# Spreading the first B row with TensorE, ScalarE's function tables loaded by hand, and a new order of units

**Trace summary.** One profiled execution on the slowest core, in us unless ns is written; L12 is line 12 of the kernel. 1 busy time (PEld: TensorE's weight loads), 2 busy tenths in 40 slices (PEclk: granted clock), 3 DMA queues, 4 the chain that ended last, 5 costly groups with the idle time before them and its releaser, 6 DMA issues.

```text
span 350.5 us, 4895 instructions; the slowest of 8 cores (344.1 to 350.5 us)
## 1 busy us (share of the span) xinstructions
PE 299.2 (85%) x1770; PEld 220.4 (63%) x1770; DVE 225.5 (64%) x394; ACT 180.6 (52%) x359; POOL 84.0 (24%) x71
## 2 busy tenths in 40 slices
PE   2694397653789989998899997999999999999996
PEld 2562264221346745556568674878778888789996
DVE  2545989999899999996753335871671053645651
ACT  1128456882557857415430637458843317764840
POOL 0170446653655855340201102000002020000000
PEclk9999589997899999999679999699999999888888
DMA  7912579631323260400000000011322000024200
GB/s 196 285 72 82 210 210 140 230 112 40 96 66 95 74 187 6 157 2 0 2 0 0 1 2 2 0 36 55 97 65 67 2 0 1 5 86 158 62 33 25
DMA packets 11587, 25.93 MB, mean 74 GB/s; under 512 B 1896, under 2 KB 4116, under 8 KB 11564
## 3 DMA queue, kind: packets, MB, share of 16 engines
q1 hardware_dynamic: 11352, 25.51, 25.9%
q10 hardware_dynamic: 212, 0.12, 0.1%
HBM read 25.12 MB, written 0.51 MB: 73 GB/s over the span
## 4 chain that ended last, share of the span: by engine, by line
PE 63%; DVE 22%; DMA 4%; issue 4%; ACT 3%; POOL 2%; SPq 1%; DVEq 0%; ACTq 0%; POOLq 0%
PE P L552 14%; DVE ring L1208 10%; PE P L622 6%; PE P L560 6%; PE P L561 5%; DVE P L1199 5%; PE P L768 3%; PE P L793 3%; PE P L792 3%; PE P L791 2%; DMA pT<-in_patches 2%; PE P L769 2%; PE P L770 2%; PE P L772 2%; PE P L771 2%
## 5 line engine op out<-in xcount | busy, mean ns | idle before, releaser
L622 PE MATMUL P<-ring,ident 128*128 128x462 f32 (+1 forms) x128 | 56.2, 569 | 22.7 <-POOL ring L1345 22.7
L1208 DVE TENSOR_TENSOR_SCAN ring<-abar,P 128x852 f32<-128x852 f32 x32 | 61.7, 1927 | 2.0 <-issue 1.2
L622 PEld LDWEIGHTS P<-ring,ident 128*128 128x128 f32 x128 | 23.6, 199 | 44.6 <-POOL ring L1345 31.3
L801 ACT ACTIVATE abar<-dt,negA 128x282 f32<-128x282 f32 x96 | 43.0, 520 | 10.1 <-DVE ring L1208 9.9
L801 ACT ACTIVATE ge<-P,vec 128x282 f32<-128x282 f32 x48 | 23.5, 498 | 41.1 <-PE P L772 40.9
L1345 POOL TENSOR_TENSOR ring<-ring,bc_early 128x846 f32<-128x846 f32 x16 | 29.3, 1829 | 31.8 <-DVE P L1199 31.8
L1345 POOL TENSOR_TENSOR ring<-ring,bc 128x846 f32<-128x846 f32 x16 | 29.3, 1834 | 28.5 <-DVE P L1199 26.4
L801 ACT ACT_TABLE_LOAD x19 | 24.4, 1283 | 8.2 <-DVE cxT L1277 4.6
L1320 POOL TENSOR_TENSOR sm<-sm,half 128x6 f32<-128x6 f32 (+1 forms) x8 | 9.5, 1187 | 70.6 <-DVE sm L1006 32.0
L552 PE MATMUL P<-ew,ge 128*128 128x192 f32 (+1 forms) x144 | 25.9, 331 | 0.0
L552 PEld LDWEIGHTS P<-ew,ge 128*128 128x128 f32 (+1 forms) x144 | 20.5, 162 | 3.9 <-issue 1.2
(11 more groups left out here) (198 smaller groups left out, 669.5 us busy)
## 6 DMA issues: line engine op xcount, KB each, us to landing
ew<-in_ew SPq DMA_DIRECT2D x6, 768.0 KB, 5.5
bc_early<-state_rows SPq DMA_DIRECT2D x16, 282.0 KB, 4.2
bc<-state_rows SPq DMA_DIRECT2D x16, 282.0 KB, 4.6
ew<-in_ew SPq DMA_DIRECT2D x6, 576.0 KB, 5.3
w_mw<-in_mw SPq DMA_DIRECT2D x1, 768.0 KB
pT<-in_cw SPq DMA_DIRECT2D x2, 288.0 KB, 3.7
w_mw<-in_mw SPq DMA_DIRECT2D x1, 576.0 KB
w_wgf<-in_wgf SPq DMA_DIRECT2D x1, 512.0 KB, 6.8
```

Source lines behind the costliest of these rows:

```text
L622: last = mm(P[:, bank + i, 0:MD * GB * (cols.stop - cols.start)], ident[:, :], h[:, :, cols], start=(k == 0), stop=(k == S - 1))
L801: return nc.scalar.activation(out_, in_, func, **kw)
L1208: T.tensor_tensor_scan(ring[:, j % NRING, :], abar[:, j % NABAR, :], bx_in_psum(), 0.0, ALU.mult, ALU.add).then_inc(s_h.sem, 1)
```

**Old kernel.**

| | before |
|---|---|
| median of 3 runs | 350.06 us (349.25 to 350.61) |
| profiled execution, its own time | 352.31 us |
| span of its slowest core (cores 344.1 to 350.5) | 350.5 us |
| TensorE busy (PE) / weight loads (PEld) | 299.2 us, 85% / 220.4 us, 63% |
| VectorE (DVE) | 225.5 us, 64% |
| ScalarE (ACT) | 180.6 us, 52% |
| GpSimd (POOL) | 84.0 us, 24% |
| table loads on ScalarE | 19 of 1283 ns, 24.4 us |
| mean granted TensorE clock, this core | 0.925 |

**Task.**

```python
h = concat([conv_patches(x) + pos, txt], axis=1)            # 32 x 141 x 192
# block 1, on layernorm(h)
z = (hn @ W_in.T) * sigmoid(hn @ W_gate.T)                  # 384 features
dt_in, Bm, Cm = split(z @ W_xproj.T, [96, 112])             # 96 + 16 + 16
dt = softplus(dt_in @ W_dt.T + b_dt)
A_bar = exp(dt[..., None] * -exp(A_log))                    # 16 states
Bx = (dt * z)[..., None] * Bm[:, :, None, :]
h_s = scan(h_t = A_bar_t * h_(t-1) + Bx_t)                  # along the tokens
y = sum_s(h_s * Cm) + D_skip * z
x = residual + y @ W_out.T
x = x + (silu(f @ W_gate_ffn.T) * (f @ W_up.T)) @ W_down.T  # f = rmsnorm(x)
# block 2, on layernorm of the sum: 12 heads of softmax attention,
# a dense gelu MLP, then 4 experts (gelu MLP 192-768-192), the top 2 of them weighted by a softmax
```

**Change tried.** Three things are changed.

1. The row of B of group A's first state no longer comes to the first bx through DRAM. A new unit b0 on TensorE multiplies a column of the identity, repeated 128 times, with `xd`, which puts row 96 of `xd` on all partitions of PSUM bank 1; the first bx reads it there. GpSimd's first hc now waits itself for the broadcast transfer (it needs the row of C).
2. ScalarE's tables are loaded by hand. `table_plan` walks through ScalarE's order, keeps one table as long as it holds every function that is wanted, and has the next one loaded straight after the last user of the one before.
3. All four orders are new. In the parts quoted below, B's three z stand together on TensorE, ScalarE's first three A.dec stand ahead of B.z, VectorE's B.dtend stands between an A.rec and an A.bx (it stood between an A.bx and an A.rec), and A's experts and B's attention are dealt out in longer runs.

```diff
-BANKS = {"conv": 1, "tr": 2, "z": 2, "xp": 1, "dt": 1, "sum_s": 2, "wout": 1, "gu": 2, "dn": 1, "qp": 1, "qk": 1, "v": 1,
+BANKS = {"conv": 1, "tr": 2, "z": 2, "xp": 1, "b0": 1, "dt": 1, "sum_s": 2, "wout": 1, "gu": 2, "dn": 1, "qp": 1, "qk": 1, "v": 1,
...
             return self.sums[g], []
+        if kind == "b0":
+            return BXB - 1, []
         ring = kind in ("sum_s", "gate", "cbt", "b2", "e1", "eo") or (kind == "tr" and k == 4)
...
 ORDER = {
     PE_: in_order(
-        "A.conv B.conv A.tr A.z*3 B.tr A.xp A.dt*3 B.z A.sum_s B.z A.sum_s B.z A.sum_s*2 B.xp A.sum_s*2 B.dt*2 "
-        "A.sum_s B.dt A.sum_s*9 A.wout*3 B.sum_s*2 A.tr B.sum_s A.gu*2 B.sum_s A.gu*2 B.sum_s A.dn*3 B.sum_s*3 "
-        "A.tr B.sum_s A.qp A.v A.qp A.qk*2 A.v A.qk*3 A.qp A.qk*2 B.sum_s A.qk*3 B.sum_s A.qk*2 A.v A.S*2 B.sum_s "
-        "A.S B.sum_s A.S A.v B.sum_s A.mt A.S*2 B.sum_s A.pl A.S B.sum_s A.S2*2 A.S B.wout A.S2 A.mt B.wout A.S2 "
-        "A.pl A.ctx B.wout A.S2*4 A.sum A.ctx B.tr A.sum B.gu*4 A.ow*2 B.dn A.ow B.dn A.tr B.dn A.m1*5 B.tr A.m1 "
-        "B.qp A.m2 B.qk A.m2 B.qk A.m2 B.qk B.qp B.qk B.qp B.qk*5 B.v B.qk*3 A.tr B.S*4 A.gate A.e1 B.S A.e1 B.v "
-        "A.e1 B.mt B.S A.e1 A.cbt B.S B.pl A.e1 B.S A.b2 A.e1 A.b2 B.v B.mt A.e1 B.S2 A.e1 A.b2 B.v A.eo B.S2 "
-        "A.e1 B.S2 A.e1 B.S2 A.e1 B.pl B.ctx B.S2 A.e1 B.sum A.eo B.S2 A.eo B.S2*2 A.eo B.ctx A.e1 B.sum A.eo*2 "
-        "B.ow*3 A.e1 B.tr A.e1*2 B.m1 A.e1 B.m1*5 A.e1 B.m2 A.e1 B.m2 A.e1 B.m2 A.e1 A.eo A.e1 A.eo A.e1 B.tr "
-        "A.e1 A.eo B.gate B.e1*2 A.eo B.e1*2 A.eo B.e1 A.eo B.e1 B.cbt B.e1 B.b2 B.e1 B.b2 B.e1 B.b2 B.e1 B.eo "
-        "B.e1 B.eo B.e1 B.eo B.e1*2 B.eo B.e1*2 B.eo B.e1 B.eo B.e1*5 B.eo B.e1 B.eo B.e1 B.eo*4"),
+        "A.conv B.conv A.tr A.z*3 B.tr A.xp A.dt*3 A.b0 B.z*3 A.sum_s*6 B.xp B.dt*3 A.sum_s*10 A.wout*3 B.sum_s*2 "
+        "A.tr B.sum_s A.gu*4 B.sum_s*2 A.dn*3 B.sum_s*3 A.tr B.sum_s A.qp*3 A.v B.sum_s A.v*2 A.qk*12 A.S*2 "
+        "B.sum_s A.v A.S*2 B.sum_s A.S B.sum_s*2 A.mt A.S*2 B.sum_s A.S A.pl B.sum_s A.mt A.S2 A.pl A.S2*2 "
+        "B.wout*2 A.S2 B.wout A.ctx A.S2*4 A.sum A.ctx B.tr A.sum B.gu*4 A.ow*3 B.dn*2 A.tr B.dn A.m1*6 B.tr A.m2 "
+        "B.qp*3 A.m2*2 B.qk*8 B.v B.qk*4 A.tr B.S B.v*3 A.gate B.S*2 A.e1*5 B.S*2 A.e1*3 B.S*2 A.e1*2 B.mt A.cbt "
+        "B.S B.pl A.b2*2 B.mt A.b2 B.S2*2 A.eo B.S2*2 A.e1 B.pl B.ctx B.S2 A.e1 B.S2 A.e1 B.S2*2 A.eo B.sum B.ctx "
+        "A.eo*2 B.sum A.e1 A.eo A.e1*2 B.ow*3 A.eo B.tr A.e1*2 B.m1*6 A.e1*2 B.m2*2 A.e1 B.m2 A.e1*3 A.eo*2 B.tr "
+        "A.eo B.gate A.eo*2 B.e1*6 B.cbt A.eo B.b2*3 B.e1*6 B.eo*2 B.e1 B.eo B.e1*5 B.eo*2 B.e1*2 B.eo*2 B.e1*4 "
+        "B.eo*5"),
     ACT_: in_order(
-        "A.tr A.z*3 B.tr A.xp A.dt*2 A.dtend A.dec B.z A.dec*3 B.z B.acc A.dec B.z A.dec*3 B.acc A.dec B.xp B.dt "
-        "A.dec*2 B.dt A.dec B.dt A.dec B.dtend A.dec B.acc A.dec*2 B.dec*2 A.setup B.dec*2 A.wout B.dec A.wout*2 "
-        "B.dec A.scale1 A.tr B.dec A.gu*2 B.dec A.gu*2 B.dec A.dn B.dec A.dn*2 B.dec*2 A.tr B.dec A.qp B.dec A.v "
-        "A.qp A.qk A.v A.qk*5 A.qp A.qk B.dec A.qk*5 A.v B.dec A.v A.mt A.S2*2 A.w1 A.S2 A.mt A.S2 A.ctx A.S2*4 "
-        "A.ctx B.tr B.gu*4 A.tr A.m1*5 B.tr A.m1 B.qp B.qk A.w1 B.qk*2 B.qp B.qk B.qp B.qk*6 B.v B.qk*2 A.tr A.e1 "
-        "A.gate B.v B.mt A.e1*4 B.mt B.v A.e1*3 B.S2 B.v B.S2*3 A.e1*2 B.ctx A.e1*2 B.S2*2 A.w1 B.S2*2 A.w1 B.ctx "
-        "A.e1*2 B.tr A.e1*2 B.m1 A.e1 B.m1*5 A.e1*6 B.tr A.e1 B.e1 B.w2 B.e1*2 B.gate B.e1*6 B.w2 B.e1*2 B.w1 "
-        "B.e1*4 B.w1 B.e1*2 B.w2 B.e1*6 B.w2 B.e1"),
+        "A.tr A.z*3 B.tr A.xp A.dt*2 A.dtend A.dec*3 B.z*2 B.acc A.dec B.z A.dec*2 B.acc A.dec*4 B.acc B.xp A.dec "
+        "B.dt*3 B.dtend A.dec*5 B.dec*5 A.wout*3 A.setup A.scale1 B.dec A.tr B.dec A.gu*2 B.dec A.gu*2 B.dec "
+        "A.dn*3 B.dec*3 A.tr B.dec A.qp*3 B.dec*2 A.v*3 A.qk*12 B.dec A.v A.mt*2 A.S2*3 A.w1 A.S2 A.ctx A.S2*4 "
+        "A.ctx B.tr B.gu*4 A.tr A.m1*2 A.w1 A.m1*4 B.tr B.qp*3 B.qk*8 B.v B.qk*4 A.tr B.v*3 A.e1*5 A.gate A.e1*4 "
+        "B.mt A.e1 B.mt A.w1 B.S2*4 B.ctx B.S2*4 A.e1*3 B.ctx A.w1 A.e1*3 B.tr A.e1*2 B.m1*6 A.e1*2 B.w2*2 A.e1*4 "
+        "B.tr B.gate B.e1*9 B.w1 B.e1*3 B.w1 B.e1*6 B.w2 B.e1*3 B.w2 B.e1*3"),
     DVE_: in_order(
-        "A.conv A.norm A.scale B.conv B.norm A.z B.scale A.z*2 A.x1 B.x1 A.neg A.dt*2 A.dtend A.bx A.rec A.bx "
-        "A.rec A.bx B.z A.rec A.bx A.rec A.bx B.z A.rec A.bx A.rec B.z A.bx A.rec A.bx A.rec A.bx A.rec A.bx "
-        "A.rec A.bx A.rec A.bx A.rec A.bx A.rec A.bx B.dtend A.rec A.bx A.rec A.bx A.rec B.bx B.rec B.bx A.y "
-        "B.rec B.bx B.rec A.norm B.bx B.rec B.bx B.rec B.bx B.rec A.gu B.bx A.gu B.rec B.bx A.gu*2 B.rec B.bx "
-        "B.rec B.bx A.norm B.rec A.scale B.bx B.rec B.bx A.qp B.rec A.qp B.bx B.rec B.bx A.qp B.rec B.bx B.rec "
-        "A.S*3 B.bx A.S B.rec A.S*2 A.pl A.S B.y A.S B.wout*2 A.w1 A.pl B.wout B.norm B.scale A.sum*2 B.gu*2 A.x3 "
-        "B.gu*2 B.dn A.ow*3 B.dn*2 B.norm B.scale B.qp A.m2*2 A.w1 A.m2 A.norm B.qp*2 A.scale B.S*2 A.xs B.S*2 "
-        "A.gate B.S A.top B.S A.cbt B.S B.pl B.S B.x3 A.b2*3 B.pl A.eo B.sum A.w1 A.eo*3 A.w1 B.sum B.ow A.eo*2 "
-        "B.ow*2 B.m2*3 B.norm A.eo B.scale A.eo B.xs A.eo B.gate A.eo B.gl*3 B.top B.w2 A.eo*2 B.gl B.cbt B.gl*2 "
-        "B.b2*3 B.gl*2 B.w2 B.gl*3 B.eo B.w1 B.eo B.gl B.eo B.gl B.eo B.gl*2 B.w1 B.eo*2 B.gl*2 B.w2 B.gl*4 B.eo "
-        "B.gl*2 B.eo B.w2 B.gl B.eo*4"),
+        "A.conv A.norm A.scale B.conv B.norm A.z B.scale A.z*2 A.x1 B.x1 A.dt A.neg A.dt A.dtend A.bx A.rec A.bx "
+        "B.z A.rec A.bx A.rec A.bx A.rec A.bx A.rec B.z*2 A.bx A.rec A.bx A.rec A.bx A.rec A.bx A.rec A.bx A.rec "
+        "A.bx A.rec A.bx A.rec B.dtend A.bx A.rec A.bx A.rec A.bx A.rec A.bx A.rec B.bx B.rec B.bx A.y B.rec B.bx "
+        "B.rec A.norm B.bx B.rec B.bx B.rec B.bx A.gu B.rec A.gu B.bx B.rec B.bx A.gu*2 B.rec B.bx B.rec B.bx "
+        "A.norm B.rec A.scale B.bx B.rec B.bx B.rec B.bx A.qp*3 B.rec B.bx B.rec B.bx A.S*2 B.rec A.S*2 B.bx A.S "
+        "B.rec A.S*3 A.pl B.y A.pl B.wout*3 B.norm A.w1 B.scale A.sum*2 B.gu*2 A.x3 B.gu*2 A.ow*3 B.dn*3 B.norm "
+        "B.scale A.m2 B.qp*3 A.m2*2 A.norm A.scale B.S A.w1 A.xs A.gate B.S*4 A.top B.S*2 A.cbt B.S B.pl A.b2 "
+        "A.eo A.b2 A.w1 B.pl A.b2 B.sum A.eo*3 B.sum B.x3 A.w1 B.ow*3 A.eo*2 B.m2*3 B.norm B.scale A.eo*2 B.w2 "
+        "B.gate B.xs A.eo*3 B.top B.cbt B.gl*3 A.eo B.gl*3 B.b2*3 B.w1 B.gl*3 B.eo*3 B.gl*2 B.w2 B.gl*4 B.w1 "
+        "B.eo*2 B.w2 B.gl*3 B.eo*2 B.gl*3 B.w2 B.gl*2 B.eo B.gl B.eo*4"),
     POOL_: in_order(
-        "A.norm B.norm A.acc A.hc*16 B.hc*2 A.norm B.hc*4 A.h0w B.hc*2 A.norm B.hc*8 B.norm B.h0w A.x5 B.norm "
-        "A.norm A.h1x B.x5 B.norm B.h1x")}
+        "A.norm B.norm A.acc A.hc*16 B.hc*2 A.norm B.hc*2 A.h0w B.hc*5 A.norm B.hc*7 B.h0w B.norm A.x5 B.norm "
+        "A.norm A.h1x B.x5 B.h1x B.norm")}
 PLACES = place_banks()
+TABLES = {"exp_and_others": {"exp", "tanh"}, "natural_log_exp_and_others": {"exp", "ln"}, "silu_and_others": {"silu", "tanh"},
+          "gelu_and_others": {"gelu", "tanh"}}
+USES = {"z": {"tanh"}, "dtend": {"exp", "ln"}, "dec": {"exp"}, "gu": {"silu"}, "S2": {"exp"}, "m1": {"gelu"}, "gate": {"exp"},
+        "e1": {"gelu"}}
+
+
+def table_plan(order):
+
+    users = [i for i, (kind, _, _) in enumerate(order) if kind in USES]
+    after, fits, last = {}, {"exp_and_others"}, None
+    runs, at = [], None
+    for i in users:
+        now = {n for n in fits if USES[order[i][0]] <= TABLES[n]}
+        if not now:
+            runs.append((at, fits))
+            at, now = last, {n for n in TABLES if USES[order[i][0]] <= TABLES[n]}
+        fits, last = now, i
+    runs.append((at, fits))
+    for at, fits in runs[1:]:
+        after[at] = min(fits)
+    return after
...
-        s_dtp = signal("dt_done", MD)
+        s_dtp, s_b0 = signal("dt_done", MD), signal("first_state_b_spread", 0)
...
+                elif kind == "b0":
+                    pe.wait_ge(e_xpj.sem, e_xpj.at(g))
+                    mm(P[:, bank, 0:N], ident[:, R:R + 1].to_broadcast([128, 128]), xd[g][:, :], start=True, stop=True
+                       ).then_inc(s_b0.sem, 1)
...
+            nc.scalar.preload_act_table_set("exp_and_others")
             act.wait_ge(s_load["first"].sem, 16 * len(LOADS["first"]))
             A(negA[:], vec[:, VEC["alog"][0]:VEC["alog"][0] + MD * S], ACT.Exp).then_inc(s_negA.sem, 1)
             act.wait_ge(s_memset.sem, MEMSETS)
+            next_table = table_plan(ORDER[ACT_])
             for item in ORDER[ACT_]:
                 kind, g, k = item
+                spot = ORDER[ACT_].index(item)
+                if spot - 1 in next_table:
+                    nc.scalar.preload_act_table_set(next_table[spot - 1])
...
                     if k == 0:
                         dve.wait_ge(s_u.sem, s_u.at(g))
-                    dve.wait_ge(s_bc[j % NBC].sem, 16 * (j // NBC + 1))
                     if j:
```

(12 more changed lines are left out.)

**Predicted.** VectorE's scans set the pace to about 150 us, TensorE behind them with nearly fixed work. Gains of 1.7 + 1.2 + 1.6 + 1.3 = 5.8 us gave 344.3 us, between 340 and 350.

**Outcome.** Run time went down by 2.4%.

| | before | after |
|---|---|---|
| median time, 4 runs each | 350.29 us | 342.07 us |
| ratio after / before | | 0.9759 (95% interval 0.9721 to 0.9796) |
| profiled execution, its own time | 352.31 us | 342.28 us |
| span of its slowest core | 350.5 us | 340.5 us |
| spans of the eight cores, median | 345.7 us | 339.3 us |

A forecast was written before the change was run, and what follows sets the result against it.

The forecast's parts named there:

- Two table loads ahead of the first scan, and the first B row without DRAM: At the start: both 1.28 us loads hidden, first bx near 32.5 us instead of 34.20, 1.7 us gained.
- A scan that had waited 1.23 us: VectorE's scan at 49.53 us stood behind 1.23 us of idle time that earlier decs should close: 1.2 us gained.
- three additions on VectorE that GpSimd held: B.dtend's additions took 2.80 us between bx and rec; ahead of the bx GpSimd should be idle: 1.6 us gained.
- The table load in front of B's feed-forward: The load at 180.60 us, in the chain of waits starting B's feed-forward, is made earlier: 1.3 us gained.
- The new later order, with its longer runs of one kind of unit on TensorE: Longer runs of one group's units on TensorE may fill or open gaps: counted as nothing, within 3 us either way.
- The way to the slower side: TensorE's new waits in B's attention, about 5 us, and clock 0.90, another 4 us: 353 us; slower given 0.11.

**Why the prediction was right, and which of its steps was not.**

The forecast was 344.3 us, within 340 to 350, and faster; measured were 342.07 us against 350.29. The direction and the range held, but the size came out near by luck, for the sum was made of the wrong parts. It put 4.5 us of gain at the start and in the scans and 1.3 us on one table load behind them, and counted the new later order as nothing. Measured were 1.8 us ahead of A's dense MLP (2.5 us in two other traces with the same order up to there) and 5.3 us behind that mark. **The main cause is the new order from B's scores on**: with the old orders put back from there the kernel took 347.02 us, 0.9944 of the kernel before in place of 0.9759, and TensorE needed 146.7 us from A's dense MLP to the end in place of 141.8.

- **Two table loads ahead of the first scan, and the first B row without DRAM (forecast 1.7 us): about right.** Counted from ScalarE's copy of the projection that feeds the scan, the first scan came at 7.6 us in place of 8.9 (medians of eight cores), of which 1.28 us is one load. The forecast read its 1.7 us from a core that had also waited 0.44 us for the row's transfer; five of the eight cores had waited 0.11 us or less. With these two parts of the code alone, under the old orders, the kernel took 347.31 us (0.9934 of the kernel before), and A's dense MLP began 2.8 us earlier. Where that grew from 1.3 to 2.8 us is shown for 0.3 us of it only, in the third point.
- **A scan that had waited 1.23 us, as the forecast read it for ScalarE, and three additions on VectorE that GpSimd held (forecast 1.2 and 1.6 us): seen, but not kept.** The scan has no such wait any more. The additions fell from 2.80 to 1.15 us, and with that one swap undone they took 2.80 again, with a GpSimd product of 1.89 us in their midst. The Trainium skill, "GPSIMD Engine Reference", section "1. Specifications", says that GpSimd shares its access to SBUF with VectorE and contends with VectorE instructions of two SBUF inputs. The trace agrees: the addition has two such inputs, while the scan, with one of its inputs in PSUM, takes 1.93 us beside the same product. Over both, the scans of A ended 2.1 us earlier than with the old orders and the same code. At A's dense MLP that lead was gone: it began at 166.2 to 166.9 us in five traces with the new scan order and at 165.9 with the old. By three scans of B near their end a part was lost: they took 15.7 to 16.2 us in place of 14.3, with one more of the maxima of A's scores on VectorE between them, in place of a key or query unit. TensorE's granted clock there was 0.77 to 0.89 on the eight cores, where it had been 1.00 with the old scan order, and TensorE is the engine that is nearly full by then. What of this is the order and what the clock was not taken apart. The swap itself is worth something within the new order: undone, A's dense MLP began 1.3 us later.
- **The table load in front of B's feed-forward (forecast 1.3 us): mis-sized, 0.3 us.** It stood in the chain of waits, but TensorE had matmuls of its own beside it. From VectorE's last reciprocal of A's attention to A's dense MLP it took 17.7 us before and 17.4 with the table loaded ahead. A link of the chain is worth only what the next chain in line leaves of it.
- **The new later order, with its longer runs of one kind of unit on TensorE (forecast 0, within 3 us either way): the step that failed. It brought 5.3 us**, nearly as much as all terms of the sum together were to bring. Two things add up, on core 0 of each kernel. TensorE's idle time from A's dense MLP on fell from 3.4 to 1.1 us. And its busy time fell by some 3 us, though no matmul was taken away: in two stretches at full clock with equal work, 95.28 us before and 93.15 after. The first layers of the experts stand there in 28 runs before and 14 after. With the same kernel cut up into 20 runs there (nothing else changed but TensorE's order) it was 94.48 us busy, and the kernel took 345.14 us. The forecast had taken TensorE's work as fixed in amount because its count is fixed.
- **What a change of kind costs depends on the neighbour.** Beside the attention scores, whose matmuls use 64 partitions, a run of an expert layer more costs about 0.34 us (an estimate from two places of the traces). Beside an expert's second layer, whose matmuls use 128 partitions, it costs nothing that shows: a pair in turn takes 2.60 us, and in runs the two take 1.95 and 0.65 us. The Trainium skill, "TensorEngine Tiling (Array Packing)", section "Key Properties", says that a change of tiling mode drains the engine. That fits the two figures, but no run here changed the partitions alone, so that the reason is argued and not shown.
- **The way to the slower side (new waits in B's attention of 5 us, and a lower clock): real, only not in this order.** With the first three score units put together on TensorE its idle time from the first score to the fifth unit of the second pass rose from 0.3 us to 4.3 on seven cores and 5.1 on one, and the granted clock of that stretch was 0.70 to 0.81 in place of 0.82 to 0.87; the kernel took 347.24 us. The new order escapes it because B's value units and A's gate stand between the first and the second score, just while VectorE is busy with A's expert inputs and gate for 4.7 us.

The sum by the marks, medians of the cores: 1.8 us ahead of A's dense MLP and 5.3 us behind it make 7.1 us. The median span of the two profiled executions fell by 6.4 us only, as the projection ahead of the first mark came 1.3 us later in that of the kernel after, at a granted clock of 0.66 to 0.69 on seven of its cores. The time, which goes by the slowest core, fell by 8.2 us (7.1 to 9.8 by the interval). In the profiled execution of the kernel before, two cores had a clock of 0.81 and 5.7 us more in the last 48 us, but that was not the rule. In 24 executions of the kernel before, timed beside the experiments, and three of the kernel after, the median core's span was 345.5 and 337.8 us, 7.7 us less, and the slowest core lay 2.1 and 1.2 us above it.

**What to carry to other kernels.**

Once an engine is full, ask of a new order two things before counting it as nothing: who waits for whom at the places where two in-order engines meet, and how often the full engine changes from one kind of work to another. TensorE's busy time is not fixed by the count of its matmuls; compare it over stretches of equal work at equal clock. And a lead won in one stage is worth only what is left of it at the next mark with equal work behind it.

**What the runs showed of the hardware.**

- A change between kinds of matmul on TensorE can cost busy time: 2.13 us for 14 runs of expert-layer units more, and 1.33 us for 6 in another kernel, so 0.15 to 0.22 us each on average over dear and free neighbours.
- The busy time of a single matmul misleads here. The first matmul of an expert's first layer behind another kind shows 0.40 to 0.50 us against 0.29, also where a pair costs nothing more: its record starts early and overlaps the one before. Only the distance from start to start over whole units gave the cost.
- A swap of two neighbours in one engine's order moved a GpSimd product of 1.89 us onto three VectorE additions, or away from them: 1.65 us.
- A table load by hand takes the same 1.28 us as the compiler's. The Trainium skill, "ScalarE: Activation LUTs", section "What ACT_TABLE_LOAD costs", adds about 1.38 us of drain to each switch; in the kernel before, the load that started at 29.73 us ended at 31.01 and the next function started at 31.02, so that these traces show no such drain behind it:

```profile
29.73 1.28 ACT L801 ACT_TABLE_LOAD   x1
31.02 1.10 ACT L801 ACTIVATE gf<-gf 128x282 f32<-128x282 f32 x3
```

- The granted clock moved with the order, and the busy time just before does not explain it by itself. From 135 to 150 us it was 0.77 behind a stretch with 14.29 us of 15 busy in the kernel after (core 1), and 1.00 behind 13.41 us with the old orders, b0 and the tables by hand (core 0). But with B.dtend put back two cores had 0.89 behind 14.79 us, and in the last 47 us of the kernel after TensorE was busy for all but 0.03 us at 1.00. What makes it fall stays open. The two stretches of each kernel (length, then busy us of TensorE, of its weight loads, of VectorE, ScalarE and GpSimd, then clock, DMA share and GB/s):

```profile
120.00:135.00 15.00, 14.29 (x55) 8.23 (x56) 14.24 (x22) 10.65 (x26) 8.61 (x6) 1.00 0.39 120
...
135.00:150.00 15.00, 13.76 (x75) 8.77 (x74) 12.72 (x13) 6.51 (x19) 4.70 (x3) 0.77 0.27 92
```

```profile
120.00:135.00 15.00, 13.41 (x57) 7.58 (x55) 14.46 (x20) 9.10 (x24) 8.62 (x5) 1.00 0.38 132
...
135.00:150.00 15.00, 14.30 (x76) 7.92 (x76) 14.69 (x14) 7.52 (x20) 7.04 (x4) 1.00 0.26 92
```
